# Moving one output product behind the content scores in a fused vision-transformer layer

## The edit

On TensorE, in every step but the last, the output product of group 1 goes from ahead of the transposed rows of the next step to behind the content scores of both groups; that of group 0 stays. The waits for `s_ot` in front of the content scores go. The query projections change places in PSUM: the first pair of heads goes to bank 0, the second to bank 1, and their waits for `s_h1` and ScalarE's reads follow. On VectorE the residual of group 1 leaves the end of the step and goes behind the scores and the shift of group 0 in the next step.

```diff
@@ TensorE, step(s) @@
                 if before2:
-                    pe.wait_ge(s_h1[1], s - 1)
+                    pe.wait_ge(s_h1[0], s - 1)
                 elif before_:
                     pe.wait_ge(s_v[0], s)
-                project(0, 0, 1, s_qp)
+                project(0, 0, 0, s_qp)
                 project(0, H * K, 2, s_kp)
                 if before2:
-                    pe.wait_ge(s_h1[0], s - 1)
-                project(1, 0, 0, s_qp)
+                    pe.wait_ge(s_h1[1], s - 1)
+                project(1, 0, 1, s_qp)
...
-                        output_product(g)
+                        if g == 0 or final:
+                            output_product(g)
...
                 if not final:
-                    if before_:
-                        pe.wait_ge(s_ot[0], s)
                     content(0)
-                    if before_:
-                        pe.wait_ge(s_ot[1], s)
-                    else:
+                    if not before_:
                         pe.wait_ge(s_re[0], 1)
                     content(1)
+                    if before_:
+                        output_product(1)
                 if before2:
                     gate(s - 2)
@@ ScalarE, queries @@
-                    last = nc.scalar.activation(q[:, m, :], PS[:, 1 - m // 2, (m % 2) * G2:(m % 2 + 1) * G2],
+                    last = nc.scalar.activation(q[:, m, :], PS[:, m // 2, (m % 2) * G2:(m % 2 + 1) * G2],
@@ VectorE, step(s) @@
                     scores(s - 1, 0)
                     shifted(s - 1, 0)
+                    if not is_step(s, 1):
+                        residual(s - 2, 1)
                     scores(s - 1, 1)
...
                         dve.wait_ge(s_hb, s)
-                        for g in range(2):
-                            residual(s - 1, g)
+                        residual(s - 1, 0)
                     rows_low(s + 1)
```

## What the kernel has to compute

```python
q = (x @ Wq).reshape(b, t, H, K).transpose(0, 2, 1, 3) * K ** (-0.5)     # H = 8, K = 64, V = 96, t = 37
k = (x @ Wk) ...; v = (x @ Wv) ...
content = jnp.einsum('bhtk,bhsk->bhts', q + r_w_bias[None, :, None, :], k)
r_k = (pos_emb @ Wrk).reshape(2 * t - 1, H, K)
rel = relative_shift(jnp.einsum('bhtk,rhk->bhtr', q + r_r_bias[None, :, None, :], r_k))
attn = jax.nn.softmax(content + rel, axis=-1)
out = jnp.einsum('bhts,bhsv->bhtv', attn, v)
out = out.transpose(0, 2, 1, 3).reshape(b, t, H * V)
return out @ Wo + bo
# around it: h = h + attention(layernorm(h)); h = h + experts(layernorm(h))
```

## Baseline

| what | value |
|---|---|
| time, median of 3 runs | 587.59 us (584.92 to 587.62) |
| profiled execution: time, span | 584.48 us, 582.6 us |
| PE busy | 518.6 us, 89% |
| DVE busy | 429.8 us, 74% |
| ACT busy | 262.5 us, 45% |
| POOL busy | 219.3 us, 38% |
| output product, L745, L746, L747 | 35.5, 33.6, 33.5 us busy, 126 matmuls each |

### Its profile

The page is one execution under the profiler, slowest core; times in us unless marked ns, Lnnn a source line. Parts: engine busy times, 40 slices in busy tenths (PEclk is TensorE's granted clock), DMA queues, the critical chain, the costliest instruction groups (busy, mean ns, idle before and its releaser), DMA issues.

```text
span 582.6 us, 13622 instructions
## 1 busy us (share of the span) xinstructions
PE 518.6 (89%) x4841; PEld 476.1 (82%) x4841; DVE 429.8 (74%) x1029; ACT 262.5 (45%) x438; POOL 219.3 (38%) x207
## 2 busy tenths in 40 slices
PE   2999687999999999999998856778999999999982
PEld 2989587989999999999996642548999999999982
DVE  7879957587787787787786576638777876886853
ACT  1223433344354453453452137219458467477450
POOL 0356520101201202202200123067778878776564
PEclk9999888999999999999999678779999999999997
DMA  8898626211211211211211059016647637547250
GB/s 202 184 220 244 178 49 147 51 37 21 55 36 18 54 36 18 54 34 20 54 32 26 1 139 254 1 37 176 144 104 155 143 82 175 116 93 161 27 170 32
DMA packets 61901, 55.02 MB, mean 94 GB/s; under 512 B 29090, under 2 KB 52450, under 8 KB 61068
## 3 DMA queue, kind: packets, MB, share of 16 engines
q1 hardware_dynamic: 52716, 45.99, 31.1%
q0 software_dynamic: 9152, 8.59, 8.6%
HBM read 39.28 MB, written 18.27 MB: 99 GB/s over the span
## 4 chain that ended last, share of the span: by engine, by line
PE 54%; DVE 14%; ACT 9%; issue 8%; SPq 5%; DMA 4%; POOL 2%; DVEq 2%; POOLq 1%; ACTq 0%
PE PS L1052 8%; PE PS L712 7%; PE PS L754 7%; PE PS L737 5%; PE PS L1050 4%; PE PS L728 3%; PE PS L745 3%; PE PS L762 3%; ACT hTh L1249 3%; PE PS L746 2%; PE PS L747 2%; DVE hTl L1786 2%; DVE wide L1463 2%; ACT b2w L1255 2%; PE PS L720 2%
## 5 line engine op out<-in xcount | busy, mean ns | idle before, releaser
L1861 POOL TENSOR_TENSOR rs<-ve,nhalf 111x1 f32<-111x1 f32 (+2 forms) x39 | 26.4, 678 | 248.5 <-DVE ve L1483 176.1
L2002 POOL DMA_INDIRECT running_sums<-ye,gid x42 | 74.0, 1761 | 30.9 <-DVE ye L1810 22.0
L1052 PE MATMUL PS<-w2hl,hTh 128*128 128x384 f32 (+1 forms) x288 | 82.7, 357 | 0.0
L1050 PE MATMUL PS<-w2hl,hTl 128*128 128x192 f32 (+1 forms) x288 | 73.4, 255 | 3.7 <-DVE hTl L1786 3.7
L1976 POOL DMA_INDIRECT xe<-routed_rows,gid x48 | 53.4, 1112 | 41.2 <-DVE gid L1751 27.0
L1050 PEld LDWEIGHTS PS<-w2hl,hTl 128*128 128x128 f32 (+1 forms) x288 | 53.7, 186 | 6.0 <-issue 5.3
L1027 PE MATMUL PS<-xeT,w1h 128*128 128x370 f32 x252 | 56.0, 330 | 0.0
L1052 PEld LDWEIGHTS PS<-w2hl,hTh 128*128 128x128 f32 (+1 forms) x288 | 52.9, 184 | 0.5
L1786 DVE TENSOR_TENSOR hTl<-hf,hTh 128x740 fp32r<-128x740 f32 x42 | 39.0, 928 | 18.8 <-ACT hTh L1249 17.8
L712 PE MATMUL PS<-xT,wh 128*128 128x222 f32 x264 | 46.5, 286 | 2.6 <-DVE xT L1412 2.6
L1027 PEld LDWEIGHTS PS<-xeT,w1h 128*128 128x128 f32 x252 | 44.2, 188 | 0.0
(11 more groups left out here) (247 smaller groups left out, 1248.9 us busy)
## 6 DMA issues: line engine op xcount, KB each, us to landing
wide<-x SPq DMA_DIRECT2D x24, 288.0 KB, 9.3
w1r<-L_ffn_W SPq DMA_DIRECT2D x16, 384.0 KB
rel_scores<-wide SPq DMA_DIRECT2D x66, 73.0 KB
w2r<-L_ffn_W SPq DMA_DIRECT2D x8, 576.0 KB, 4.4
w1r<-L_ffn_W SPq DMA_DIRECT2D x16, 192.0 KB
wide<-rel_scores SPq DMA_DIRECT2D x22, 111.0 KB, 2.3
out<-running_sums SPq DMA_DIRECT2D x1, 1776.0 KB, 7.8
h_tokens<-narrow SPq DMA_DIRECT2D x24, 72.0 KB, 3.3
```

The source lines that it names most:

```text
L1050: pe.matmul(PS[0:n, bank, 0:D], hTl[:, c, at], w2hl[:, c, 0, :], start=(c == 0), stop=False, skip_group_check=True)
L1052: last = pe.matmul(PS[0:n, bank, 0:2 * D], hTh[:, c, at], both(w2hl[:, c, :, :]), start=False, stop=(c == HC - 1), skip_group_check=True)
L2002: p_.indirect_dma_start(sums, at, ye[0:r, e % 2, n, :], None, bounds_check=B * T + NT * 128 - 1, oob_is_err=True, compute_op=ALU.add).then ...
```

## A guess before measuring

TensorE was taken to bound the attention steps. A 0.72 us wait added against 0.13 us removed gave 0.6 us a step; eight loop steps gave 4.8 us on 587.6 us, predicted as 592.2 us, between 588.5 and 595.

## Measured

New time over old: 1.0083, so slower.

| | before | changed |
|---|---|---|
| time, median of 19 runs each | 585.01 us (582.54 to 588.01) | 590.23 us (587.28 to 592.6) |
| ratio to before | 1 | 1.0083, 95% interval 1.0064 to 1.0101 |
| profiled execution: time, span | 584.48 us, 582.6 us | 589.02 us, 587.2 us |
| step 1 starts at (first projection) | 89.06 us | 90.94 us |
| steps 1 to 9 | 204.05 us | 207.70 us |

The changed kernel is 0.8% slower. Steps 1 to 9 are the stretch in which the order on TensorE changed, and they take 3.65 us more.

A forecast was written before the change was run, and what follows sets the result against it.

The forecast's parts named there:

- a wait of 0.72 us: Transposes of the next step's rows: TensorE arrives at about 265.68, starts them at 266.40, waiting about 0.72 us for VectorE.
- The small saving: Start of the second output product: TensorE's wait for the low half of group 1 goes, saving about 0.13 us a step.
- The way to the other side: VectorE keeps its lead of over 1 us until the rows; transposes find them, saving 0.13 us a step, about 586.5 us.

## Looking back

### Why the prediction was right in the main, and where its terms were off

The prediction was a slowdown of 4.8 us, from 587.6 to 592.2 us (its own sum gives 592.4), by one mechanism: without the second output product in between, TensorE reaches the transposes of the next step's rows before VectorE has made them. The kernel went from 585.01 to 590.23 us in a first series of 19 runs each, a ratio of 1.0083 (1.0064 to 1.0101), and the ratio was 1.0063 (1.0037 to 1.0088) when the changed kernel was run again in a second series.

**The main cause.** It is that wait, and it is shown. In all nine steps the transposes wait for the normalised rows, 4.4 us in all; no such wait is in the trace of the kernel before. With TensorE's new order kept and only the rows made earlier on VectorE and GpSimd, the wait was gone, a loop step fell from 22.49 to 21.82 us, and the kernel took 582.81 us against 585.25 us before the change. With the content scores put into the gap, ahead of the transposes, the loop step was 21.87 us. With the product alone put back, and the residual and the banks left as changed, the ratio was 0.9995 (0.9968 to 1.0023).

**The size per step was predicted a little high.** The prediction had a wait of 0.72 us less 0.13 us saved, 0.59 us a step. In step 8 of the trace the wait is 0.60 us, and a loop step (mean of steps 3 to 9) grew by 0.44 us. The rows came 0.10 us earlier behind the start of the first product than before (2.39 us and not 2.49), and VectorE no longer had one of two short idle times before its statistics: it idled 3.3 us there in 16 places before and 1.5 us in 8 after. The small saving was not the move's own: with the product alone put back a loop step took 21.94 us, so the residual's new place and the banks together brought 0.11 us, and the product's move cost 22.49 - 21.94 = 0.55 us a step.

**Steps 1 and 2 were judged wrong.** The prediction said that step 1, without gate work on VectorE, would hardly wait. It lost 0.74 us: the transposes could have started at 113.72 + 0.10 = 113.82 and started at 114.56 (the bracket says 0.58). The step grew by 0.71 us. The timeline of step 1 of the changed kernel:

```profile
112.13 0.72 ACT L1111 CAST oTh<-PS 128x666 fp32r<-128x666 f32 x1 [2.18 <-PE PS L737]
...
112.88 0.85 DVE L1468 TENSOR_TENSOR oTl<-PS,oTh 128x666 fp32r<-128x666 f32 x1 [3.62 <-ACT oTh L1111]
...
113.64 0.66 DVE L1403 TENSOR_SCALAR xn<-h_all,mv,rs 111x192 f32<-111x192 f32 x2
113.72 0.26 PE L747 MATMUL PS<-woh,oTl 128*111 128x192 f32 x1
...
114.56 0.57 PE L703 MATMUL PS<-ident,xn 111*128 111x111 f32 x4 [0.58 <-DVE xn L1403]
```

VectorE had idled for 3.62 us here, but in its program the rows stand behind the low half of group 1, which waits for ScalarE's copy of what TensorE has just computed. That chain (0.72 + 0.85 + 0.66 us behind TensorE's last value matmul) is longer than one output product of about 1.8 us, however idle VectorE is. The step that failed was to put the lateness down to VectorE's load; it is the order of its program: with the rows put ahead of the low half, the transposes of step 1 followed the product's last matmul by 0.10 us. In the changed kernel the rows of step 1 were ready at 113.64 + 0.66 = 114.30, and the transposes started 0.26 us later, where step 8 shows 0.05; what filled the rest isn't shown.

Step 2 was one of the eight loop steps that the prediction put at 0.6 us more each, and it became 0.13 us shorter. Its transposes waited like the others, but a wait for the normalised probabilities in the middle of the step was gone. Before:

```profile
122.28 1.03 PE L728 MATMUL PS<-ident,wide 111*111 111x111 f32 x8 [0.58 <-DVE wide L1456]
```

and changed:

```profile
124.15 1.03 PE L728 MATMUL PS<-ident,wide 111*111 111x111 f32 x8
...
136.06 0.57 PE L703 MATMUL PS<-ident,xn 111*128 111x111 f32 x4 [0.65 <-DVE xn L1403]
```

**Adding up, and luck.** 0.71 - 0.13 + 3.07 = 3.65 us in steps 1 to 9, against 4.8 predicted; steps 2 to 9, to which the prediction gave all of it, make up 2.94 us. The medians differ by 5.2 us in the first series and 3.0 us in the second; 3.65 us is 0.62%, about what the second says, and lies just below the first's interval, which begins at 0.64%. The rest of the first series isn't explained by a step of the kernel. In the first profile the changed kernel came to step 1 later by 1.9 us, and in the second at the same 89.06 us as the kernel before: that part is scatter of the start and not the change. So it is in part luck that the forecast, a ratio of 592.2 / 587.6 = 1.0078, came so near to 1.0083. The forecast also started from a median of three runs, 2.6 us above that of 19.

**The way to the other side was rightly doubted.** VectorE did get ahead: its idle 1.37 us before the residual vanished, and the scores began earlier against TensorE's next step. But in the middle of the step it then waited 2.04 us for TensorE's transposed probabilities, where it had waited 0.56 us. The lead became idle time there, and the rows were only the 0.10 us earlier that are named above.

The Trainium skill, "Perfetto Trace Analysis", section "Optimization Strategy", advises to look for the gaps on the bounding engine, find what each of them waits for, and make that start sooner or end faster. The trace agrees: the 0.60 us gap per step named its producer, and starting that producer earlier brought 0.67 us per step.

### What to carry to other kernels

Work that sits between a producer's start and its consumer on an in-order engine may be hiding that producer; before moving it, see when the thing behind it becomes ready (here 2.39 us after the start of a product that lasts 1.8 us), and either put other ready work in the gap or make the producer earlier. An earlier start of one engine's work is worth little if that engine's next wait on the bounding engine comes before the point that matters (here the idle time in that wait grew from 0.56 to 2.04 us). When you pull a producer forward, follow it through every in-order engine on its way: a first try here, which made the rows earlier in VectorE's order alone, only moved the wait to GpSimd's order (a loop step took 22.43 us and not 22.49); with GpSimd's order changed too it took 21.82 us.

### What the runs showed of the hardware that was not expected

The start before step 1 scatters by nearly as much as the change costs in steps 1 to 9: over eight profiles with nearly the same start code, step 1 began between 88.18 and 91.60 us. TensorE waits there for a piece of the image; two examples are the kernel before and the changed kernel. Before, timeline and windows:

```profile
37.59 0.87 PE L670 MATMUL PS<-ident,wide 128*128 128x128 f32 x6 [1.22 <-DMA wide<-x]
```

```profile
35.00:45.00 10.00, 8.78 (x61) 8.44 (x60) 7.10 (x22) 2.65 (x4) 5.22 (x5) 1.00 1.03 220
```

Changed:

```profile
39.06 1.54 PE L670 MATMUL PS<-ident,wide 128*128 128x128 f32 x6 [3.15 <-DMA wide<-x]
```

```profile
35.00:45.00 10.00, 6.85 (x28) 6.46 (x27) 5.05 (x16) 0.80 (x1) 3.75 (x4) 0.66 1.02 218
```

After a wait of 1.22 us the granted clock stayed at 1.00, the level of 2.4 GHz; after 3.15 us the mean over 35 to 45 us was 0.66, so a part of that stretch ran at 1.2 GHz, and 28 matmuls were done in it and not 61. There the late piece cost the wait and the slower matmuls behind it. The Trainium skill, "TensorE: Matmul & The Clock Gate", section "What's actually happening", says that the array's clock is throttled when it has been idle and that activity releases it; the trace agrees, with 0.66 behind the longer wait.

Over all eight profiles, the four with a wait of 1.07 to 1.57 us kept 1.00 in that stretch, and the four with 2.01 to 3.50 us had 0.66 or 0.83. The three with the longest waits (2.78 us and more) began step 1 last, at 90.94 us or later; but the one with 2.01 us and a clock of 0.83 began it at 88.28 us, so a fall of the clock here doesn't by itself make the start late. Whole runs scatter in the same way: in the second series the kernel before took 582.26 to 583.46 us in its runs with a mean granted clock of 0.956 or 0.957, and 584.33 to 587.67 us in those with 0.946 or 0.947.
